# Pair sums of a two-layer interaction network: x transposed by VectorE, and other chunks for the last layers

### What does this kernel compute?

```python
e = jnp.stack([tbl_0[ids[:, 0]], ..., tbl_38[ids[:, 38]]], axis=1)   # (1024, 39, 32)

def cin_layer(h0, h, W):
    Wr = W.reshape(F0, Fi, K)
    return jnp.einsum('bid,bjd,ijk->bkd', h0, h, Wr)

conv1   = cin_layer(e, e, W1)                 # K = 128
hidden1 = conv1[:, :64, :]
final1  = conv1[:, 64:, :]
conv2   = cin_layer(e, hidden1, W2)           # K = 128
z = jnp.sum(jnp.concatenate([final1, conv2], axis=1), axis=2)
h = jnp.concatenate([z, dense_ctx], axis=1)   # (1024, 208)
h = relu(h @ W_top1 + b_top1)                 # 512
h = relu(h @ W_top2 + b_top2)                 # 256
y = h @ W_top3                                # 1
```

### What does the change do?

Three things change. First, x for the pair sums no longer goes through TensorE and PSUM: SyncE loads it with two transfers into xg, laid out as four groups of 32 partitions, VectorE transposes it in blocks of 32x32 straight into hx, and ScalarE makes the four blocks of xblk from hx. The columns of a granule are ordered accordingly (in the ids, in the copy of bank_H and in the matmuls of the products). Second, the pair layers (conv2, final1: PAIRS) and the dense layers (TOPS) have chunks of their own; the first 8 granules are done in two chunks of 4, and the last 4 granules have their pair layers in two chunks of 2, the first of which stands ahead of the last granule's pair sums. Third, gathers fetch 125 partitions instead of 128, and the sum of the two halves of the final1 weights comes at granule 2 instead of 6.

```diff
-    CHUNKS = [(0, 8), (8, 16), (16, 24), (24, 28), (28, 32)]
...
-        xh = sb("xh", [XH, NO, HALF])
+        xg = sb("xg", [P, NO, 2, COLS // G4])
...
-                        out=gath[:, k % NG, j, :], out_offset=None, in_=table,
+                        out=gath[0:LANES + 1, k % NG, j, :], out_offset=None, in_=table,
...
+            def lanes_x(k, b):
+                return bass.AP(xs_d.tensor, (k * XROWS + b * XB) * COLS, [[COLS // G4, G4], [COLS, XB], [1, COLS // G4]])
...
-                sp.dma_start(xh[:, k % NO, :], xs_d[k, 0:F, :].rearrange("f (h c) -> f h c", h=2)).then_inc(s_xh[k % NO], 16)
+                for b in range(2):
+                    sp.dma_start(xg[:, k % NO, b, :], lanes_x(k, b)).then_inc(s_xg[k % NO], 16)
...
-                if k == 6:
+                dve.wait_ge(s_xg[k % NO], 32 * (k // NO + 1))
+                if k >= 2:
+                    dve.wait_ge(s_pg, NF * (k - 1))
+                for b in range(2):
+                    last = nc.vector.transpose(hx[:, k % 2, :, HID + b * XB:HID + (b + 1) * XB],
+                                               xg[:, k % NO, b, :].rearrange("p (t c) -> p t c", c=XB))
+                last.then_inc(s_xt, 1)
+                if k == 2:
...
-                for h in range(2):
-                    tiles = slice(h * TH, (h + 1) * TH)
-                    copy(hx[:, k % 2, tiles, HID:HXW], src[:, :, :, h])
-                    for g in range(G4):
-                        part = slice(g * D, (g + 1) * D)
-                        last = copy(xblk[part, k % 2, tiles, g, :], src[part, :, :, h])
+                for g in range(G4):
+                    part = slice(g * D, (g + 1) * D)
+                    last = copy(xblk[part, k % 2, :, g, :], hx[part, k % 2, :, HID:HXW])
                 last.then_inc(s_xc, 1)
...
-            def transpose_x(k):
-                pe.wait_ge(s_xh[k % NO], 16 * (k // NO + 1))
-                if k > 0:
-                    pe.wait_ge(s_xc, k)
-                for t in range(TH):
-                    last = nc.tensor.transpose(bank_X[:, t * XH:(t + 1) * XH], xh[:, k % NO, t * P:(t + 1) * P], ident_f[0:XH, 0:XH])
-                last.then_inc(s_xt, 1)
...
                 if k < NK:
-                    transpose_x(k)
                     main(k, (3, 4))
+                else:
+                    behind(NK)
                 if k > 0:
                     gram(k - 1, 0)
                     gram(k - 1, 1)
...
-CONV2_AT = [
-    [(9, 0, 5), (10, 5, 10), (11, 10, 15), (12, 15, 20)],
-    [(17, 0, 5), (18, 5, 10), (19, 10, 15), (20, 15, 20)],
-    [(25, 0, 10), (26, 10, 20)],
-    [(29, 0, 20)],
-    [(33, 0, 20)],
-]
-CONV2_ENDS = [12, 20, 26, 29, 33]
-FINAL1_AT = [13, 21, 27, 30, 33]
-MLP1_AT = [14, 22, 27, 30, 33]
-MLP2_AT = [15, 23, 28, 31, 33]
+PAIRS = [(0, 4), (4, 8), (8, 16), (16, 24), (24, 28), (28, 30), (30, 32)]
+TOPS = [(0, 4), (4, 8), (8, 16), (16, 24), (24, 28), (28, 32)]
+CONV2_AT = [[(5, 0, 20)], [(9, 0, 20)], [(17, 0, 10), (18, 10, 20)], [(25, 0, 10), (26, 10, 20)], [(29, 0, 20)], [(32, 0, 20)],
+            [(33, 0, 20)]]
+CONV2_ENDS = [at[-1][0] for at in CONV2_AT]
+FINAL1_AT = [6, 10, 19, 27, 30, 32, 33]
+MLP1_AT = [6, 10, 19, 27, 30, 33]
+MLP2_AT = [7, 11, 20, 28, 31, 33]
...
-    field, sample = (flat // granule) % fields, flat % granule
+    field = (flat // granule) % fields
+    sample = np.arange(granule).reshape(-1, 4).T.reshape(-1)[flat % granule]
```

More of the change, by code:

```diff
@@ L35, in build @@
     PL = len(SHIFTS)
-    XH = 2 * F
+    XB = 32
     HXW = HID + F
@@ L45, in build, with conv2_count, mlp_count @@
     RING = 16
-    CHUNKS = [(0, 8), (8, 16), (16, 24), (24, 28), (28, 32)]
-    NM = 2 + MC1 + MC2 + 1
+    NM = MC1 + MC2 + 1
+    def conv2_count(c):
+        return 2 * c + NM * sum(b <= PAIRS[c][0] for a, b in TOPS)
+    def mlp_count(c):
+        return 2 * sum(b <= TOPS[c][1] for a, b in PAIRS) + NM * c
     NG, NX, NO = 4, 4, 2
@@ L88, in build @@
         op = sb("op", [ROWS, NO, PL, COLS])
-        xh = sb("xh", [XH, NO, HALF])
+        xg = sb("xg", [P, NO, 2, COLS // G4])
         z = sb("z", [ROWS, NP, COLS])
         h_sb = sb("h_sb", [P, HALF])
-        hx = sb("hx", [P, 2, TILES, HXW])
+        hx = sb("hx", [P, 2, TILES, HID + 2 * XB])
         xblk = sb("xblk", [P, 2, TILES, G4, F])
@@ L105, in build @@
         bank_T = pb("bank_T")
-        bank_X = pb("bank_X")
         bank_G = [pb("bank_G0"), pb("bank_G1")]
@@ L122, in build @@
         s_op = [[sem(f"s_op{n}_{i}") for i in range(PL)] for n in range(NO)]
-        s_xh = [sem(f"s_xh{n}") for n in range(NO)]
+        s_xg = [sem(f"s_xg{n}") for n in range(NO)]
         s_z = sem("s_z")
@@ L138, in in_chunk, with in_top @@
         def in_chunk(c):
-            a, b = CHUNKS[c]
-            return (a % RING) * G, (b - a) * G
+            a, b = PAIRS[c]
+            top = max(a0 for a0, b0 in TOPS if a0 <= a)
+            return (a % RING) * G, (b - a) * G, a * G, (a - top) * G
+        def in_top(c):
+            a, b = TOPS[c]
+            return a * G, (b - a) * G
         def write_rows(engine, k):
@@ L160, in _ @@
                     pool.indirect_dma_start(
-                        out=gath[:, k % NG, j, :], out_offset=None, in_=table,
-                        in_offset=bass.IndirectOffsetOnAxis(ap=ids_sb[:, k, j:j + 1], axis=0)).then_inc(s_gath[k % NG], 16)
+                        out=gath[0:LANES + 1, k % NG, j, :], out_offset=None, in_=table,
+                        in_offset=bass.IndirectOffsetOnAxis(ap=ids_sb[0:LANES + 1, k, j:j + 1], axis=0)).then_inc(s_gath[k % NG], 16)
         @block.sync
@@ L184, in _ @@
                     sp.wait_ge(s_xt, k - NO + 1)
-                sp.dma_start(xh[:, k % NO, :], xs_d[k, 0:F, :].rearrange("f (h c) -> f h c", h=2)).then_inc(s_xh[k % NO], 16)
+                for b in range(2):
+                    sp.dma_start(xg[:, k % NO, b, :], lanes_x(k, b)).then_inc(s_xg[k % NO], 16)
                 if k == 0:
                     write_rows(sp, 1)
-            sp.wait_ge(s_fc, NM * len(CHUNKS))
+            sp.wait_ge(s_fc, 2 * len(PAIRS) + NM * len(TOPS))
             sp.dma_start(out.rearrange("b o -> o b"), y_sb).then_inc(s_out, 16)
@@ L240, in copy_hidden @@
                     act.wait_ge(s_ht, k)
-                copy(h_sb[:, :], bank_H[k % 2][:, :]).then_inc(s_h, 1)
+                copy(h_sb[:, :].rearrange("p (t g d) -> p g t d", t=TH, g=G4),
+                     bank_H[k % 2][:, :].rearrange("p (g t d) -> p g t d", t=TH, g=G4)).then_inc(s_h, 1)
             def copy_hiddenT(k):
@@ L255, in place_x @@
                     act.wait_ge(s_pg, NF * (k - 1))
-                src = bank_X[:, 0:TH * XH].rearrange("p (t f h) -> p t f h", t=TH, h=2)
-                for h in range(2):
-                    tiles = slice(h * TH, (h + 1) * TH)
-                    copy(hx[:, k % 2, tiles, HID:HXW], src[:, :, :, h])
-                    for g in range(G4):
-                        part = slice(g * D, (g + 1) * D)
-                        last = copy(xblk[part, k % 2, tiles, g, :], src[part, :, :, h])
+                for g in range(G4):
+                    part = slice(g * D, (g + 1) * D)
+                    last = copy(xblk[part, k % 2, :, g, :], hx[part, k % 2, :, HID:HXW])
                 last.then_inc(s_xc, 1)
@@ L270, in copy_pg @@
                     if j == 0:
-                        for c, (a, b) in enumerate(CHUNKS):
+                        for c, (a, b) in enumerate(PAIRS):
                             if a <= k - RING < b:
-                                act.wait_ge(s_fin, NM * c + 2)
+                                act.wait_ge(s_fin, conv2_count(c) + 2)
                     src = bank_G[(NF * k + j) % 2][:, 0:(t1 - t0) * G4 * F].rearrange("p (s f) -> p f s", f=F)
@@ L280, in copy_pg, with finished @@
                     last.then_inc(s_pgc, 1)
-            def finished(c, n):
-                act.wait_ge(s_fin, NM * c + n + 1)
+            def finished(n):
+                act.wait_ge(s_fin, n + 1)
                 return bank_C[n % 2]
             def end_conv2(c):
-                at, n = in_chunk(c)
-                copy(c2_sb[:, 0:n], finished(c, 0)[0:K2, 0:n]).then_inc(s_fc, 1)
+                _, n, _, place = in_chunk(c)
+                copy(c2_sb[:, place:place + n], finished(conv2_count(c))[0:K2, 0:n]).then_inc(s_fc, 1)
             def end_final1(c):
-                at, n = in_chunk(c)
-                col = CHUNKS[c][0] * G
-                b = finished(c, 1)
+                _, n, col, _ = in_chunk(c)
+                b = finished(conv2_count(c) + 1)
                 copy(f1_sb[0:FIN1, col:col + n // 2], b[0:FIN1, 0:n // 2])
@@ L297, in end_mlp1 @@
             def end_mlp1(c):
-                at, n = in_chunk(c)
+                col, n = in_top(c)
                 if c == 0:
@@ L301, in end_mlp1 @@
                 for m in range(MC1):
-                    nc.scalar.activation(r1[:, m, 0:n], finished(c, 2 + m)[:, 0:n], ACT.Relu, bias=bt1_sb[:, m:m + 1]).then_inc(s_fc, 1)
```

(78 more changed lines are left out.)

### What does the profiler show before the change?

One profiled execution on the slowest core, in us unless ns is written; L12 is line 12 of the kernel. 1 busy time (PEld: TensorE's weight loads), 2 busy tenths in 40 slices (PEclk: granted clock), 3 DMA queues, 4 the chain that ended last, 5 costly groups with the idle time before them and its releaser, 6 DMA issues.

```text
span 497.3 us, 7057 instructions
## 1 busy us (share of the span) xinstructions
PE 420.2 (85%) x2304; PEld 220.9 (44%) x2304; DVE 292.0 (59%) x454; ACT 286.3 (58%) x915; POOL 314.5 (63%) x324
## 2 busy tenths in 40 slices
PE   0043578798778899899999999999999999999967
PEld 0001133343333255455554545555546555565556
DVE  3342537666677777667666767857666865756000
ACT  1002066658545577566776666677677664667742
POOL 4777777777777777777777777777777774000000
PEclk9998599979988899999999999999999999999979
DMA  8573778888788898888888888888788887760000
GB/s 241 116 201 85 189 205 249 218 230 239 208 211 233 225 257 225 229 233 241 226 223 244 227 238 246 242 229 238 230 241 225 256 230 216 243 221 3 0 1 0
DMA packets 43931, 99.64 MB, mean 200 GB/s; under 512 B 9803, under 2 KB 21973, under 8 KB 43766
## 3 DMA queue, kind: packets, MB, share of 16 engines
q1 hardware_dynamic: 32002, 90.37, 61.6%
q0 software_dynamic: 10240, 5.26, 8.3%
q10 hardware_dynamic: 1652, 3.56, 2.6%
HBM read 90.76 MB, written 8.39 MB: 199 GB/s over the span
## 4 chain that ended last, share of the span: by engine, by line
POOL 47%; PE 28%; issue 15%; DMA 4%; ACT 3%; SPq 1%; DVE 0%; ACTq 0%
POOL gath L160 47%; PE bank_H L336 12%; PE bank_C L336 10%; PE bank_G L336 5%; DMA xh<-xs_d 2%; DMA gath<-in_table,ids_sb 1%; PE bank_T L343 1%; ACT gq L235 1%; ACT pq L235 1%; SPq L182 1%; DMA base_sb<-in_base 1%; PE bank_X L351 1%; ACT xblk L235 0%; ACT top L235 0%; ACT hx L235 0%
## 5 line engine op out<-in xcount | busy, mean ns | idle before, releaser
L160 POOL DMA_INDIRECT gath<-in_table,ids_sb x320 | 314.3, 982 | 102.2 <-issue 97.2
L212 DVE TENSOR_TENSOR z<-op 117x512 f32<-117x512 f32 x448 | 281.7, 695 | 156.5 <-issue 102.1
L336 PE MATMUL bank_H<-z,w1s 117*64 117x512 f32 x896 | 230.4, 638 | 62.6 <-DVE z L212 62.1
L336 PEld LDWEIGHTS bank_H<-z,w1s 117*64 117x64 f32 x896 | 56.5, 141 | 166.2 <-issue 102.8
L336 PEld LDWEIGHTS bank_G<-xblk,hx 128*103 128x103 f32 x512 | 68.7, 171 | 51.8 <-issue 34.9
L235 ACT ACTIVATE hx<-bank_T 128x512 f32<-128x512 f32 x32 | 19.3, 602 | 118.1 <-PE bank_T L343 108.3
L336 PE MATMUL bank_G<-xblk,hx 128*103 128x156 f32 x512 | 85.2, 310 | 0.9 <-ACT hx L235 0.7
L235 ACT ACTIVATE gq<-bank_G 39x156 f32<-39x156 f32 (+5 forms) x288 | 80.3, 279 | 3.3
L235 ACT ACTIVATE xblk<-bank_X 32x156 f32<-32x156 f32 x256 | 74.3, 290 | 2.2
L235 ACT ACTIVATE pq<-bank_G 64x240 f32<-64x240 f32 (+1 forms) x192 | 64.5, 336 | 6.6 <-PE bank_G L336 2.5
L336 PE MATMUL bank_C<-pq,w2f 128*128 128x256 f32 (+1 forms) x200 | 38.5, 350 | 2.4 <-ACT gq L235 2.4
(11 more groups left out here) (19 smaller groups left out, 70.2 us busy)
## 6 DMA issues: line engine op xcount, KB each, us to landing
op<-xs_d SPq DMA_DIRECT2D x160, 468.0 KB
gath<-in_table,ids_sb POOLq DMA_INDIRECT x320
xh<-xs_d SPq DMA_DIRECT2D x32, 156.0 KB
xs_d<-gath SPq DMA_DIRECT2D x32, 140.0 KB
xs_d<-gath SPq DMA_DIRECT2D x32, 100.0 KB
w2f<-in_w ACTq DMA_DIRECT2D x1, 1280.0 KB, 8.9
wt_sb<-in_wt ACTq DMA_DIRECT2D x1, 512.0 KB, 11.5
xs_d<-gath SPq DMA_DIRECT2D x32, 15.0 KB
```

The source lines that it names most:

```text
L160: pool.indirect_dma_start(out=gath[:, k % NG, j, :], out_offset=None, in_=table, in_offset=bass.IndirectOffsetOnAxis(ap=ids_sb[:, k, j:j + ...
L212: nc.vector.tensor_tensor(z[:, n, cols], op[:, k % NO, a, cols], op[:, k % NO, b, cols], ALU.mult).then_inc(s_z, 1)
L336: return nc.tensor.matmul(dst, lhsT, rhs, start=first, stop=last)
```

### How fast was the old version?

| what | value |
|---|---|
| time, median of 3 runs | 501.49 us (500.08 to 502.4) |
| the profiled execution's own time | 499.06 us |
| its span in the profile | 497.3 us |
| PE busy | 420.2 us (85%) |
| DVE busy | 292.0 us (59%) |
| ACT busy | 286.3 us (58%) |
| POOL busy | 314.5 us (63%) |
| DMA | 99.64 MB, mean 200 GB/s |
| PE busy from 350 to 400 us | 49.96 of 50 us |
| DMA rate from 150 to 440 us | 232 to 239 GB/s |
| last gather | ends at about 416 us |

### Faster or slower?

New time over old: 1.2203, so slower.

| | before | after |
|---|---|---|
| time, median of 4 runs | 501.24 us | 611.41 us (609.4 to 614.38) |
| ratio, 95% interval | | 1.2203 (1.2141 to 1.2265) |
| span in the profile | 497.3 us | 608.5 us |
| last gather begins | 416.0 us | 527.1 us |
| from there to the end | 81.3 us | 81.4 us |

A forecast was written before the change was run, and what follows sets the result against it. Gathers were taken to pace the kernel to 313 us, TensorE's own work from 337 us; 501.5 - 2.7 - 1 - 2 gave about 496, a little more gain before the last load 495 us, range 486 to 503.

The forecast's parts named there:

- The gathers pace most of the kernel: GpSimd gathers, ten a granule at 0.98 us plus 0.30 us between, about 12.5 us a granule, lead the waits to 313 us.
- 125 rows for 128 make a gather cheaper in proportion: GpSimd gathers: 0.02 us less each if proportional, some 5 us by gather 240; 2 us counted as gain.
- The strongest way to the other side: x loads in 256 packets of 1 KB lengthen the 10.88 us load by 1 us or more: about 508 us; slower overall 0.12.
- The tail, counted as 0: Last pair layers, split: half runs ahead of the last pair sums and delays them, halves may not cost half; 0 us.
- 2.7 us gained from TensorE's x transposes: TensorE behind 337 us, about ten granules: x transposes removed, 0.27 us a granule, 2.7 us gained.
- 1 us from ScalarE: ScalarE's placing of x falls from 2.9 to 1.8 us, on the chain only for the last granules: 1 us gained.
- the early chunks, counted as nothing: First granules: smaller chunks only move work into time paced by the gathers; no gain.
- VectorE's transposes are off the chain: Two added VectorE transposes a granule cost nothing on the chain, since VectorE is 59% busy.

### Why was the prediction wrong?

The main cause of the slowdown is the gather of 125 rows. With that edit alone the kernel before took 600.09 us instead of 500.17, about 100 of the 110 us; with 128 rows put back alone, the changed kernel fell from 611.41 to 538.87 us. GpSimd needs 1.21 us at the least, and 1.33 us on average, for an indirect transfer of 125 partitions, against 0.94 and 0.98 us for 128; with 112 partitions it needs 0.93 us at the least. Gathers set the pace, ten to a granule, so a granule went from 12.8 to 16.3 us, at ten times the mean gather and the 0.30 us behind it.

- *The gathers pace most of the kernel.* Right, and the reason why the loss is so large: 320 x 0.35 us = 112 us came in almost whole. With that edit alone 9 us were given back at the end, where the rest behind the last gather's start shrank from 81.3 to 72.1 us; in the changed kernel, whose tail is longer, it was 81.4. The forecast's own sum was a little off: ten times 0.98 + 0.30 us is 12.8 us, not 12.5.
- *The step that failed: 125 rows for 128 make a gather cheaper in proportion, counted as 2 us gained.* The cost of a gather does not go by its rows: 16 rows fewer saved 0.011 us, 3 rows fewer cost 0.27 us at the least. The row in hand held one size only, and a proportion was drawn from it. What goes with the loss is how the rows are parted: a gather's rows travel in 16 packets of 8 rows with 128 partitions and in 16 of 7 rows with 112, but in 5 of 25 rows with 125. The rule of the Trainium skill, "DMA: Bandwidth & Descriptors", section "Why a DMA increments its semaphore by 16 and not by 1", that a transfer runs on the largest number of engines, up to 16, that divides the slowest dimension of both its sides, would give 5 engines for 125 rows and 16 for 112 or 128. The packets agree with it. Why GpSimd's own instruction takes longer with it, no view here shows, and only these three counts were tried.
- *The strongest way to the other side: the x load in 1 KB packets lengthens the loads, about 508 us.* The load was the right suspect, for another reason and of another size. With gathers of 128 rows and an unsplit end, the kernel took 531.37 us; with the same 1 KB packets spread by transfers whose source begins with a dimension of 32 instead of 4, it took 500.94 us. So 30 us (27 by the lowest times, and 31 with the end left split, 538.87 against 507.95 us), and not from the packets of data, which stayed. The spread load leaves 56 packets of 4 bytes more a granule, which fits a load that went from 4 engines to 16; that the transfers also became four instead of two was not tried apart. In the measured result this cost is hardly seen: the gathers' 16.3 us a granule is longer than the 14.0 us that the loads allow, and no write's issue took over 0.98 us there, against 7.78 us with gathers of 128 rows.
- *The tail, counted as 0.* It costs 7 us: 507.95 us with the last pair layers split, 500.94 us unsplit, the rest of the change kept. Half the columns did not take half the time: 92 matmuls of 64 and 32 columns took 6.05 us at full clock, and 92 of 128 and 64 columns had taken 4.46 + 1.69 = 6.15 us. The 40 matmuls of conv2 alone kept TensorE busy for 4.6 us with 64 columns as with 128. So the split doubles the time of this work; the first half delays the last pair sums, and the second ran at 0.55 of the clock (10.67 us), where the whole chunk had run at 0.79 (8.02 us). "May not cost half" was said, and then priced at nothing.
- *2.7 us gained from TensorE's x transposes and 1 us from ScalarE.* The sizes were right: a granule of TensorE's became 0.28 us shorter (0.27 forecast), and the four placing copies took 4 x 0.465 = 1.86 us (1.8 forecast). Yet with gathers, x load and end mended the kernel was at 0.9978 (0.9931 to 1.0025) of before: no gain that can be told from none. The trace shows a new wait beside it: TensorE's waits for ScalarE ahead of the pair sums and their weight loads grew between 100 and 400 us from under 10 us to 13.7 and 23.3 us. That this is what took the gain was not tried by itself. Nor were the early chunks, counted as nothing, and the earlier sum of the final1 weights tried apart: a loss in them would look the same.
- *VectorE's transposes are off the chain.* They took 0.42 us each and left the gathers at 0.98 us; as a delay of ScalarE they do show, as just said.

### What carries over to other kernels?

A stage that paces the kernel is the last place for a saving by proportion: look for a row with another size of the same instruction, and where there is none, put a bound on both sides of the term. Look at the outermost dimension of every access pattern that a change touches, not only at its bytes; 125 for 128 partitions and a leading 4 for a leading 32 cost 100 and about 30 us here. A chunk made smaller to shorten the tail helps only where its matmuls get shorter with their columns, so read that from two sizes in the trace first.

### What did the runs show that was not expected?

- An indirect gather on GpSimd took 0.93 us for 112 partitions, 0.94 us for 128 and 1.21 us for 125 (medians; the shortest are at most 0.01 us below). The difference was there from the first gathers on, before any load of x. The 125 rows went in 5 packets of 25 rows, the 128 in 16 of 8.
- A load that is badly spread does not show as a long wait for itself: SyncE stood 6 to 7 us in the issue of the next write on its queue, while the DMA share fell to about 0.6 for 5 us of every granule.
- Two costs of one change did not add up: 100 us and 30 us, each measured with the other absent, and 7 us for the end, came to 110 us together. Put on top of the 30, the gathers of 125 rows cost 73 us (538.87 to 611.41) and not 100: the slower pace covers the other.
